# Attention: a fourth PSUM bank for the row-maximum scores, taken from the pair for turns and projections

### What is the reference?

```python
# x: (4, 512, 512), H = 32 heads of DH = 16, HKV = 8 key heads, G = 4
q = (x @ Wq.T).reshape(b, t, H, DH).transpose(0, 2, 1, 3)
k = (x @ Wk.T).reshape(b, t, HKV, DH).transpose(0, 2, 1, 3)
v = (x @ Wv.T).reshape(b, t, HKV, DH).transpose(0, 2, 1, 3)
q = q * cos + _rotate_half(q) * sin
k = k * cos + _rotate_half(k) * sin
qg = q.reshape(b, HKV, G, t, DH)
scores = jnp.einsum('bhgtd,bhkd->bhgtk', qg, k) / math.sqrt(DH)
scores = jnp.where(causal[None, None, None], scores, jnp.finfo(jnp.float32).min)
attn = jax.nn.softmax(scores, axis=-1)
ctx = jnp.einsum('bhgtk,bhkd->bhgtd', attn, v)
out = ctx.reshape(b, H, t, DH).transpose(0, 2, 1, 3).reshape(b, t, E)
return out @ Wo.T
```

### What was edited?

The scores for the row maxima rotate through four banks (0 to 3) where they had three (0 to 2). The transposed scores move from banks 3 and 4 to 4 and 5, and the accumulator of `weighted` from 5 to 6. All turns and products of the loop use bank 7, where they had 6 and 7 in alternation. `spare` is unchanged; its waits follow from `places`. The arithmetic and the order of the instructions are unchanged.

```diff
--- before.py
+++ after.py
@@ -47,6 +47,7 @@
 SIDE_AT = (0, 1, 2, 3, 5, 7, 9, 11, 13, 15, 17, 19)
 STORE_AT = (5, 13, 21)
 CONSTANTS = 14
+SCORE_BANKS = 4
 LOADS, LOAD = 10, 1512
 LATE = NE * NW - LOADS * LOAD
 RANK = 16
@@ -138,8 +139,8 @@
             if first_half(n) is not None:
                 rest.append(("q", first_half(n)))
         rest.append(("ctx", ATT - 1))
-        for i, key in enumerate(rest):
-            use(key, 6 + i % 2)
+        for key in rest:
+            use(key, 7)
         return places
 
     places = bank_places()
@@ -165,14 +166,14 @@
         side = m.acc[:, NT - TPB:NT, :].rearrange("p t d -> p (t d)")
         by_cos, by_sin, rest = (side[:, i * QK:(i + 1) * QK] for i in range(3))
         ps = ctx.enter_context(nc.psum_tensor("ps_banks", [P, 8, 512], F32))
-        ps_o = ps[:, 5, :]
+        ps_o = ps[:, 6, :]
         block = ctx.enter_context(nc.Block(no_gpsimd_drain=True))
         bank = lambda *key: ps[:, places[key][0], :]
         blocks = lambda x: x.rearrange("p (k n) -> p k n", n=P)
         heads = lambda x: x.rearrange("p (h d) -> p h d", d=DH)
         columns = lambda tile: slice(tile % TPB * P, (tile % TPB + 1) * P)
-        score_bank = lambda n, k: ps[:, (n * RA + k) % 3, :]
-        scoreT_bank = lambda n, r: ps[:, 3 + (n * RB + r) % 2, :]
+        score_bank = lambda n, k: ps[:, (n * RA + k) % SCORE_BANKS, :]
+        scoreT_bank = lambda n, r: ps[:, SCORE_BANKS + (n * RB + r) % 2, :]
         weights = lambda n, j: pT[(n * TPB + j) % 3]
 
         @block.sync
@@ -564,8 +565,8 @@
                 w = (i + 1) * P
                 if k == 0:
                     pe.wait_ge(s.qs_in[n % BUF], 64 * (n // BUF + 1))
-                if n * RA + k >= 3:
-                    pe.wait_ge(s.row_max, n * RA + k - 2)
+                if n * RA + k >= SCORE_BANKS:
+                    pe.wait_ge(s.row_max, n * RA + k - SCORE_BANKS + 1)
                 out = score_bank(n, k)
                 for o, h in enumerate(hs):
                     nc.tensor.matmul(out[:, o * w:(o + 1) * w], qs[n % BUF][0:KS, h, i * P:(i + 1) * P], ks[n % BUF][0:KS, 0:w], start=True, stop=False)
```

### What does the profiler show before the change?

The page is one execution under the profiler, slowest core; times in us unless marked ns, Lnnn a source line. Parts: engine busy times, 40 slices in busy tenths (PEclk is TensorE's granted clock), DMA queues, the critical chain, the costliest instruction groups (busy, mean ns, idle before and its releaser), DMA issues. The chain is left out here.

```text
span 1465.3 us, 19907 instructions
## 1 busy us (share of the span) xinstructions
PE 1264.1 (86%) x6983; PEld 897.1 (61%) x6983; DVE 836.7 (57%) x1636; ACT 637.4 (43%) x1172; POOL 297.0 (20%) x329
## 2 busy tenths in 40 slices
PE   5399899989788788629999899998999799799997
PEld 4255455555344366416666477877787687687886
DVE  4576677676567356552222255657856747646644
ACT  2135454554455634303333244555453645436433
POOL 3112232232222212112222102012111402301100
PEclk9589999999899889859999999999999999999999
DMA  4321311311334213474444545416434322222240
GB/s 160 105 58 29 96 40 43 94 41 43 93 106 133 71 51 144 172 301 135 149 146 152 192 119 200 145 65 190 171 135 145 102 85 97 84 94 87 87 136 36
DMA packets 89553, 165.88 MB, mean 113 GB/s; under 512 B 10672, under 2 KB 51152, under 8 KB 87152
## 3 DMA queue, kind: packets, MB, share of 16 engines
q1 hardware_dynamic: 83136, 143.90, 29.3%
q0 software_dynamic: 6320, 20.71, 5.1%
HBM read 117.13 MB, written 47.19 MB: 112 GB/s over the span
## 5 line engine op out<-in xcount | busy, mean ns | idle before, releaser
L432 DVE TENSOR_REDUCE row_max<-ps_banks 128x1 f32<-128x512 f32 (+3 forms) x352 | 218.1, 638 | 107.8 <-PE ps_banks L572 105.9
L313 ACT ACTIVATE weightsT<-ps_banks 128x512 f32<-128x512 f32 (+1 forms) x352 | 184.8, 562 | 148.4 <-PE ps_banks L588 146.4
L571 PE MATMUL ps_banks<-k_stack,q_stack 96*128 96x256 bf16 (+3 forms) x512 | 145.5, 319 | 37.8 <-DMA k_stack<-k_stack 36.8
L242 POOL TENSOR_SCALAR_AFFINE_SELECT weightsT<-weightsT 128x512 f32<-128x512 f32 x128 | 79.7, 635 | 300.9 <-ACT weightsT L313 300.9
L588 PE MATMUL ps_banks<-q_stack,k_stack 98*128 98x256 bf16 (+3 forms) x512 | 133.1, 312 | 6.3 <-DMA q_stack<-maxT 3.4
L1473 ACT CAST act_h<-act 128x512 fp32r<-128x512 f32 x60 | 37.1, 619 | 174.6 <-DVE act L1627 174.6
L77 PE MATMUL ps_up<-xc,gate_up_h 128*128 128x512 f32 x240 | 98.9, 412 | 16.3 <-DVE act L1627 16.3
L572 PE MATMUL ps_banks<-causal,ident 128*128 128x128 bf16 x512 | 103.9, 228 | 0.0
L596 PE MATMUL ps_banks<-weightsT,v_pad 128*32 128x512 f32 (+3 forms) x1024 | 101.7, 471 | 1.2 <-POOL weightsT L242 1.2
L1153 PE MATMUL slot_ps_g<-experts,slot_xT 128*128 x376 | 95.3, 397 | 7.4 <-issue 1.3
L77 PE MATMUL ps_gate<-xc,gate_up_h 128*128 128x512 f32 x240 | 95.8, 399 | 4.6 <-ACT silu L1460 2.3
(11 more groups left out here) (249 smaller groups left out, 2632.4 us busy)
## 6 DMA issues: line engine op xcount, KB each, us to landing
slot_y<-slot_y SPq DMA_DIRECT2D x47, 256.0 KB, 2.8
raw_g<-folded_g SPq DMA_DIRECT2D x17, 512.0 KB, 3.3
xc<-xnT SPq DMA_DIRECT2D x8, 1024.0 KB, 8.7
wo_raw<-folded_g SPq DMA_DIRECT2D x16, 512.0 KB, 3.4
experts<-in_experts SPq DMA_DIRECT2D x10, 756.0 KB, 4.4
q_parts<-qkT_parts SPq DMA_DIRECT2D x48, 128.0 KB
q_stack<-q_parts SPq DMA_DIRECT2D x32, 192.0 KB
experts<-in_experts SPq DMA_DIRECT2D x2, 2364.0 KB, 10.8
```

The costliest lines, as they stand in the source:

```text
L242: nc.gpsimd.affine_select(out=weights(n, j)[:, :, 0:P], in_=weights(n, j)[:, :, 0:P], compare_op=ALU.is_ge, fill=0.0, base=0, pattern=[[0, ...
L313: nc.scalar.activation(weights(n, j)[:, hs[0]:hs[-1] + 1, 0:w], scoreT_bank(n, r)[:, 0:len(hs) * w].rearrange("p (h n) -> p h n", n=w), AC ...
L432: nc.vector.tensor_reduce(row_max[n % 2][:, at:at + (len(hs) - 1) * TPB + 1:TPB], score_bank(n, k)[:, 0:len(hs) * w].rearrange("p (h n) -> ...
L571: nc.tensor.matmul(out[:, o * w:(o + 1) * w], qs[n % BUF][0:KS, h, i * P:(i + 1) * P], ks[n % BUF][0:KS, 0:w], start=True, stop=False)
```

### How fast was the old version?

| | |
|---|---|
| median of 3 runs | 1463.83 us (1460.49 to 1465.8) |
| profiled execution | 1467.06 us, its span 1465.3 us |
| PE (TensorE matmul) busy | 1264.1 us, 86% |
| PEld (its weight load) busy | 897.1 us, 61% |
| DVE (VectorE) busy | 836.7 us, 57% |
| ACT (ScalarE) busy | 637.4 us, 43% |
| POOL (GpSimd) busy | 297.0 us, 20% |
| mean granted TensorE clock | 0.935 of full |

### What was predicted before the run?

The prediction took TensorE to bound the attention stage, busy 232.50 of 255 us. Waits of 31 and 4 us, less 5 us regained and about 3 us absorbed, gave +27 us: 1491 us, range 1474 to 1505 us.

### Faster or slower?

Slower: a run takes 3.4% more time than it did.

The changed kernel takes 1515.48 us (median; 1512.02 to 1517.1) against 1464.82 us for the kernel before, measured beside it: a ratio of 1.0338, 95% interval 1.0311 to 1.0364. It is 51 us slower. The profiled execution of the changed kernel is the fastest of its runs, 1512.02 us with a span of 1510.3 us; that of the kernel before is slower than each of its other runs, 1467.06 us with a span of 1465.3 us. So the two spans are only 45.0 us apart.

The account below looks back on a forecast made before the run.

Parts of the forecast that it names:

- The new waits, 35 us in sum: Attention loop on TensorE: single-bank waits of 2.6 us for each of 12 tiles, 31 us, plus 4 us in three iterations.
- That all of it lies on the path that sets the end: Attention loop: all the new waits lie on TensorE in order, the path that sets the end; +27 us after deductions.
- The 5 us given back by the fourth score bank: Scores in the attention loop: waiting for the reduction four groups back, not three, regains 0 to 5 us; 5 subtracted.
- The 3 us absorbed in waits for transfers: Attention loop on TensorE: some of the new waits are absorbed in existing waits for transfers, about 3 us subtracted.
- No term for the granted clock: TensorE in the attention loop: the forecast summed waits and deductions to +27 us, with nothing for the clock.
- the 8 us wrongly taken off: Attention loop: the deductions from the new waits, 5 us regained by the fourth bank and about 3 us absorbed.
- The strongest case for the other side: Score weight loads: all 26.6 us given back, new waits absorbed down to 15 us, 1452 us; faster by over 0.3%: 0.04.

### Why was the prediction wrong?

The measured loss is 51 us, where +27 us and at most 1505 us were forecast (1491 us as the middle). The main cause is that all turns and projection products share one PSUM bank: with three score banks as before and that single bank alone, the kernel took 1515.79 us, the time of the changed kernel (1515.48 us), against 1470.17 us for the kernel before on that chip. Below, "the stretch" is the part of the attention loop with the 12 preparations of tiles, from the first to the 23rd turn of the maxima: 308.97 us before, 355.08 us after.

1. *The new waits, 35 us in sum: right.* They came to 36.3 us, and TensorE's idle time in the stretch grew by 34.0 us. The parts, read off the timeline of the kernel before, held. The turn of k waits for ScalarE's copy and VectorE's subtraction of the turned q, 1.46 us each time, 17.5 us in all (forecast 1.4 us each). The turn of q waits 0.56 us for the normalization (forecast 0.6). The turn of the maxima and the kv product wait 7.5 and 3.9 us, against 3.8 us for the kv product before, 0.63 us more a tile (forecast 0.6); in three iterations the kv product waits 1.5 us for the low part of the tile, 4.5 us in all (forecast 1.3 us each).

2. *That all of it lies on the path that sets the end: right.* The stretch became longer by the whole idle time and more. With the eight matmuls of one weighted product moved into the longest gap of each of the 12 tiles, that wait fell from 17.5 to 8.1 us, TensorE's idle time by 6.7 us, and the kernel took 13.0 us less than with the single bank alone on the same chip.

3. *The 5 us given back by the fourth score bank: wrong.* Leaving that bank out changed nothing that can be seen (1515.79 against 1515.48 us on two chips, ratios 1.0295 and 1.0338 with overlapping intervals). The prediction took the 26.6 us that named row_max for waits of weight loads for a score bank. In the trace of the kernel before, TensorE's matmuls were busy throughout all 27 of these waits, and the scores' own matmuls waited 0.8 us for row_max in the stretch. One that was followed back lies behind eight weighted products of 1.06 us, and the reduction that had to free its bank had ended 2.5 us earlier. With four banks the same row reads 28.6 us. Such a wait isn't time that TensorE loses, so no bank gives it back.

4. *The 3 us absorbed in waits for transfers: wrong in the place.* The wait for the loads of k went from 3.3 to 3.6 us, and the rest of the span changed by 1.1 us. What was absorbed, 2.1 us, came off TensorE's wait for the normalized tile, 17.9 us before and 15.8 us after, so the size was nearly met by another wait.

5. *No term for the granted clock: the step that failed most.* The sum counted waits at their own length. The same instructions of the stretch kept TensorE busy 294.70 us instead of 282.62 us, 12.1 us more, and the lower of its two clock levels, 1.2 GHz, held for 54.6 us of it instead of 34.1 us. What the lower level costs is plain in the profile: the eight weighted products of 1.06 us take 1.93 us there, in this row of the kernel before,

```profile
248.58 1.93 PE L596 MATMUL ps_banks<-weightsT,v_pad 128*32 128x512 f32 x8
```

in a stretch in which TensorE was busy throughout, behind an idle piece of 1.59 us that ended at 246.90 (the second of these rows has a granted clock of 0.52):

```profile
246.90 0.66 PE L542 MATMUL ps_banks<-ident,qkv_xn 128*128 128x128 f32 x4 [1.59 <-DVE qkv_xn L390]
```

```profile
248.00:251.40 3.40, 3.40 (x17) 1.08 (x16) 1.94 (x4) 0.95 (x3) 0.63 (x1) 0.52 0.66 145
```

From 1.06 and 1.93 us, 0.45 us of each us at the lower level is lost: an estimate of 9 us for the 20.5 us more, beside the measured 12.1 us. So the clock accounts for most of the longer busy time; the other 3 us are not explained. In four other kernels the busy time of the stretch moved with the lower level in the same way: -4.8 us with 10.2 us less of it (q and k turned in one bank, the rest in a pair), -0.4 us with the same time (k's turn in a bank of its own, the rest in one), +8.5 us with 17.1 us more (the changed kernel with its longest gap filled by matmuls of its own), +12.2 us with 20.5 us more (the single bank with three score banks).

The Trainium skill, page "TensorE: Matmul & The Clock Gate", Part 1, says that the throttled clock is the default and that activity releases it. This trace agrees in so far as the lower level took more of the stretch once TensorE idled more (54.6 us against 34.1 us), but one of the kernels below had more idle time and less of the lower level. By the Trainium skill, page "TensorE: Matmul & The Clock Gate", Terms, an estimate of the penalty is the time at the lower level times one half: 10 us for the 20.5 us more, beside the measured 12.1 us.

Together: 27 us, plus the 8 us wrongly taken off, plus 12 us of longer busy time, less 1 us (new waits of 36.3 us instead of 35, of which 2.1 us were absorbed), is 46 us, the 46.1 us by which the stretch grew. The medians are 51 us apart and the two profiled spans 45 us, since the profiled execution was the fastest of the changed kernel's runs and a slow one of the kernel before. The idle time alone, 34 us on 1464.82 us, would have stayed inside the range, at about 1499 us.

*What is shown of the clock, and what isn't.* The 12 us, like the time at the lower level, are not in proportion to the waits. With the k turn alone made to wait, by one bank for the turns of q and k and a pair for the rest (idle +18.7 us) the lower level held for 23.9 us, less than before, and the kernel lost 14.5 us, less than its waits. With the other waits alone, by a bank of its own for the turn of k (idle +17.7 us), it held for 34.1 us, as before, and the kernel lost 16.2 us. With both, one bank for all, it held for 54.6 us. So the waits of the two halves nearly add (36.4 us against 33.1 us for one bank alone), and the kernels' times don't (30.7 us against 45.6 us). These times at the lower level are of one execution for each kernel, and between the 11 executions of the kernel before the whole span had from 179 to 200 us of it, worked out from their granted clocks. The means over all executions still differ the same way: 190 us before, 179 and 189 us with the two halves, 207 us with one bank alone, 204 us in the changed kernel. That the two halves' clock losses don't add is therefore measured; why is not. When TensorE multiplied weights into an unused bank during the waits of the kernel with one bank alone, the lower level in the stretch fell from 54.6 to 37.5 us and the stretch by 5.5 us, although no work of the kernel could start earlier. That hints that TensorE's idling brings the lower level, but in the whole executions the ranges overlap (177 to 202 us against 193 to 215 us), and so do the intervals of the times, so it isn't shown. Which idle pieces bring the lower level, and why each half alone brought none, stays open.

The strongest case for the other side, 1452 us by giving back the 26.6 us of weight loads, had no footing: TensorE was busy in all of them.

### What carries over to other kernels?

Before moving a PSUM bank from one user to another, check that the matmuls of the user that is to gain it, and not only their weight loads, wait for a bank, and look up for each user that is to share, one at a time, what reads the bank just ahead: two turns back to back in one bank serialize turn, copy and subtraction. Such waits on an in-order TensorE can be summed well from the timeline of the kernel before; where it is busy nine tenths of a stretch, leave room above the sum for the granted clock, in the range if not in the sum, and take no credit for absorption that no row shows. If a bank must be shared, put independent matmuls between its users: eight of them between the turns of q and k of each of 12 tiles gave back 13 us of the 46 us.

### What was unexpected of the hardware?

Waits at different places gave different clocks, with no simple order. Idle time up by 18.7 us, 17.5 us of it in front of the turn of k, went with less time at the lower level (23.9 us against 34.1 us; 179 us against 190 us in the mean of the whole executions) and with TensorE busy 4.8 us less for the same instructions. Idle time up by 34.0 us went with 54.6 us. And 120 extra, useless matmuls in the waits did not make the stretch longer: it was 5.5 us shorter than without them, in one execution of each.
